# A third place in PSUM for pairs of transposed scores, behind the last maxima of the last group

**Profile.** How to read it: one execution, slowest core, us unless ns; L and a number is a source line. 1 busy time by engine, 2 the same in 40 slices (tenths; PEclk the granted TensorE clock), 3 DMA queues, 4 the chain that set the end, 5 groups by cost and what they waited for, 6 DMA issues and landing times. The chain is left out here.

```text
span 5465.4 us, 110097 instructions
## 1 busy us (share of the span) xinstructions
PE 5202.0 (95%) x44960; PEld 2137.4 (39%) x44960; DVE 5005.0 (92%) x9733; ACT 4033.4 (74%) x4877; POOL 202.1 (4%) x157
## 2 busy tenths in 40 slices
PE   8787999999999999999999999999999999999667
PEld 5453333333333333333333333333333333332345
DVE  4698999999999999999999999999999999992388
ACT  3233777777787777777777777877877777778469
POOL 2111000000000000000000000000000000000222
PEclk8998999999999999999999999999999999999778
DMA  5576003003003003011030030030030000000531
GB/s 153 166 188 129 15 7 46 7 5 48 5 6 47 6 5 48 5 25 28 7 46 6 5 48 5 6 46 7 5 48 5 7 5 6 5 7 5 152 101 49
DMA packets 196836, 206.25 MB, mean 38 GB/s; under 512 B 59375, under 2 KB 174706, under 8 KB 196270
## 3 DMA queue, kind: packets, MB, share of 16 engines
q1 hardware_dynamic: 192754, 189.67, 16.6%
q10 hardware_dynamic: 3584, 9.64, 0.6%
HBM read 119.39 MB, written 79.23 MB: 36 GB/s over the span
## 5 line engine op out<-in xcount | busy, mean ns | idle before, releaser
L941 DVE TENSOR_REDUCE tile_max<-s_ps 128x1 f32<-128x512 f32 (+1 forms) x8092 | 4344.3, 613 | 76.3 <-PE s_ps L818 69.6
L923 ACT ACTIVATE P<-st_ps 128x896 f32<-128x896 f32 x4200 | 3623.6, 914 | 948.7 <-PE st_ps L828 946.5
L828 PE MATMUL st_ps<-A,B 64*128 64x448 bf16 x16800 | 2114.3, 349 | 6.7 <-ACT P L923 0.2
L837 PE MATMUL o_ps<-P,V 128*17 128x448 f32 x16800 | 1986.9, 545 | 4.8 <-ACT P L923 4.8
L818 PE MATMUL s_ps<-B,A 63*128 63x512 bf16 (+1 forms) x8092 | 1727.0, 356 | 52.9 <-DVE tile_max L941 32.5
L818 PEld LDWEIGHTS s_ps<-B,A 63*128 63x128 bf16 x8092 | 573.2, 93 | 1751.3 <-DVE tile_max L941 1506.4
L828 PEld LDWEIGHTS st_ps<-A,B 64*128 64x128 bf16 x16800 | 1021.5, 94 | 470.4 <-ACT P L923 172.6
L837 PEld LDWEIGHTS o_ps<-P,V 128*17 128x17 f32 x16800 | 278.0, 95 | 665.7 <-issue 649.4
L1283 POOL TENSOR_TENSOR h<-h,att 112x768 f32 (+1 forms) x28 | 50.6, 1808 | 4699.1 <-DVE att L1196 4680.5
L513 DVE TENSOR_REDUCE tile_max<-s_ps 128x1 f32<-128x448 f32 x308 | 174.7, 616 | 43.4 <-PE s_ps L381 43.4
L1192 DVE RECIPROCAL rec<-c_ps 112x48 f32<-112x48 f32 x28 | 12.7, 454 | 195.9 <-PE c_ps L1135 193.0
(11 more groups left out here) (122 smaller groups left out, 1512.9 us busy)
## 6 DMA issues: line engine op xcount, KB each, us to landing
qk_scratch<-parts SPq DMA_DIRECT2D x84, 336.0 KB, 2.2
B<-qk_scratch SPq DMA_DIRECT2D x288, 98.0 KB, 8.7
A<-qk_scratch SPq DMA_DIRECT2D x288, 98.0 KB, 7.8
ctx_scratch<-ctx_sb SPq DMA_DIRECT2D x84, 224.0 KB, 1.9
cx<-ctx_scratch SPq DMA_DIRECT2D x28, 672.0 KB, 5.5
v_scratch<-v_sb SPq DMA_DIRECT2D x28, 357.0 KB, 3.6
V<-v_scratch SPq DMA_DIRECT2D x12, 816.0 KB, 14.2
pe_sb<-in_pe SPq DMA_DIRECT2D x28, 336.0 KB, 4.7
```

The costliest lines, as they stand in the source:

```text
L828: return nc.tensor.matmul(st_ps[:, r, e, 0:TILE], B[g][at, r, s, k * CHUNK:(k + 1) * CHUNK], A[g][at, r, s, it * TILE:(it + 1) * TILE], st ...
L837: mm = nc.tensor.matmul(o_ps[32 * h:32 * h + VW, 0:TILE], V[g][:, k, h, :], P[:, (g + step) % PB, h // 2, h % 2, :], start=(k == 0), stop= ...
L923: nc.scalar.activation(P[:, (g + step) % PB, r, :, :], st_ps[:, r, :, 0:TILE], ACT.Exp).then_inc(p_done, 1)
L941: nc.vector.reduce_max(tile_max[p][:, e, r, k - PORTIONS[p][0], m:m + 1], s_ps[:, bk, 0:width], axis=AX.X).then_inc(s_read, 1)
```

**Starting point.**

- time, median of 3 runs: 5459.32 us (5450.77 to 5468.8)
- profiled execution: its time / its span: 5467.3 us / 5465.4 us
- TensorE (PE) busy: 5202.0 us, 95%
- VectorE (DVE) busy: 5005.0 us, 92%
- ScalarE (ACT) busy: 4033.4 us, 74%
- L923, exponentials, 4200 of 128x896: 3623.6 us, mean 914 ns
- L828, transposed scores, 16800 matmuls: 2114.3 us, mean 349 ns
- L837, values, 16800 matmuls: 1986.9 us, mean 545 ns
- L941, maxima, 8092 tiles: 4344.3 us, mean 613 ns

**Task.**

```python
q, k, v = (split_heads(hidden_states @ W.T + b) for W, b in ...)
scores = jnp.einsum('bhid,bhjd->bhij', q, k) / jnp.sqrt(HEAD_DIM)
scores = scores + _chebyshev_bias(alphas, s, dtype)[None]
probs = jax.nn.softmax(scores, axis=-1)
ctx = jnp.einsum('bhij,bhjd->bhid', probs, v)
```

**Change tried.** In steps 93 to 174 of the last group the pairs of transposed scores go through three places in turn instead of two. The third place lies in the first two banks of what was `s_ps`, which is now the end of one tensor with `st_ps`. `PAIRS` is 2, `PER_STEP` 4, `left` is 0 in the last group alone, and `turns[1][0]` is 368, so that `THREE` is 93. The wait of a pair on `p_done` is for one exponential fewer from step 94 on, and the first pair there waits for the last copy out of the ring as well.

```diff
-        st_ps = ctx.enter_context(nc.psum_tensor("st_ps", [128, PAIRS, 2, 512], FP32))
-        s_ps = ctx.enter_context(nc.psum_tensor("s_ps", [128, SB, 512], FP32))
+        banks_ps = ctx.enter_context(nc.psum_tensor("st_s_ps", [128, 2 * PAIRS + SB, 512], FP32))
+        s_ps = banks_ps[:, 2 * PAIRS:, :]
...
+        THREE = -(-turns[len(PORTIONS) - 2][0] // PER_STEP) + 1
+
+        def pair_place(step, r, left):
+            return (PAIRS * (step - THREE) + r) % 3 if not left and step >= THREE else r
...
-            def score(g, it, k, r, e, s):
+            def score(g, it, k, r, e, s, place):
                 at = slice(e * HALF_ROWS, (e + 1) * HALF_ROWS)
-                return nc.tensor.matmul(st_ps[:, r, e, 0:TILE], B[g][at, r, s, k * CHUNK:(k + 1) * CHUNK],
+                return nc.tensor.matmul(banks_ps[:, 2 * place + e, 0:TILE], B[g][at, r, s, k * CHUNK:(k + 1) * CHUNK],
...
                         for r in range(PAIRS):
-                            pe.wait_ge(p_done, ready + r)
+                            turn_by = PAIRS * (step - THREE) + r if not left else -1
+                            if turn_by == PAIRS:
+                                pe.wait_ge(rows_done, index(n, len(PORTIONS) - 1) + 1)
+                            pe.wait_ge(p_done, ready + r - int(turn_by >= PAIRS))
                             for s in range(SETS):
                                 for e in sides:
-                                    mm = score(g, it, k, r, e, s)
+                                    mm = score(g, it, k, r, e, s, pair_place(step, r, left))
...
-                            nc.scalar.activation(P[:, (g + step) % PB, r, :, :], st_ps[:, r, :, 0:TILE], ACT.Exp).then_inc(p_done, 1)
+                            at = 2 * pair_place(step, r, left)
+                            nc.scalar.activation(P[:, (g + step) % PB, r, :, :], banks_ps[:, at:at + 2, 0:TILE], ACT.Exp).then_inc(p_done, 1)
```

**After the run.** The kernel needs nearly the same time, 0.22% less.

The kernel after takes 5447.6 us (median of 20 runs, 5440.86 to 5460.8), beside 5460.15 us (5441.95 to 5471.87) for the kernel before on the same chip. The ratio is 0.9978, with a 95% interval of 0.9972 to 0.9985: 12 us less (8 to 15 us).

The account below looks back on a forecast made before the run. The prediction took ScalarE and TensorE to share the limit behind the last group's maxima, with a gapless ScalarE capping the gain: 0.16 x 82 = 13 us, so 5459.3 - 13 = 5446 us, range 5438 to 5456 us.

Parts of the forecast that it names:

- The main cause: Last group, steps 93 to 174: the second pair waits for an exponential, delaying values and the next first pair; 1.90 us a step.
- The 0.58 us: Last group, two places: the second pair of scores waits 0.58 us for the exponential that empties its place.
- The size: Last group behind its maxima: 1.74 us a step expected, 0.16 x 82 = 13 us less in all.
- the three context copies: On the way through the last group's steps: they give up a little on top of the 13 us.
- What sets 1.74 us: Last group after the change: ScalarE alone needs 3.47 / 2 = 1.735 us a step; TensorE's shorter step, 1.74 us, almost keeps up.
- the cap of 13 us: Last group's 82 steps: a gapless ScalarE limits the gain to 82 x 0.16 = 13 us, plus little from context copies.
- wrong floor for ScalarE: Last group's steps: ScalarE alone needs 1.735 us a step, from four back-to-back exponentials in 3.47 us.
- The counter-argument: Last group: matmuls writing a third place stretch 164 exponentials by 0.05 us each, no gap closed; 5468 us, no separate chance given.
- The path to the end: Last group's stretch: the next phase reads the stored context, so the stretch lies on the path and moves forward whole.
- The new wait for VectorE's last copy: Start of the third place's use: the one new wait, for a copy VectorE finishes soon after its last maxima; nothing added.

**Why the prediction was right, and in which step it was not.**

**The main cause: right.** The prediction said that with two places the second pair of scores waits for the exponential that empties its place, that the values stand behind that pair in TensorE's order, and that the next first pair comes late for ScalarE. The kernel after with its three places kept and the old wait put back (each pair waits for the exponential two before it) took 5460.3 us beside 5459.1 us for the kernel before (ratio 1.000, 0.9989 to 1.0011), and the stretch behind the last maxima (from VectorE's last copy of the last group to the last context copy) went back from 147.1 to 159.3 us. The earlier release of a pair is the whole of the 12 us.

The loop behind it runs over two steps of the kernel before: 0.05 us from the end of an exponential to the second pair of scores, 0.49 us to the values, 0.87 us to the next first pair, 0.66 us to its exponential, and 1.73 us for two exponentials, together 3.80 us, as measured. The first line here is the next first pair: the values in front of it start at 5097.80 us, its exponential at 5099.33 us. The second line is the last values of the stretch, used below:

```profile
5098.67 0.94 PE L828 MATMUL st_ps<-A,B 64*128 64x448 bf16 x8
...
5106.65 0.95 PE L837 MATMUL o_ps<-P,V 128*17 128x448 f32 x8 [0.32 <-ACT P L923]
```

The loop was tested at both ends, with two places. Exponentials narrowed from 448 to 384 queries, 1.51 us for two, gave 3.58 us; scores made from one of their two sets of rows, 0.38 us less TensorE work in the loop, gave 3.42 us. The 0.58 us that the prediction gave as the wait of the second pair is idle time of the weight loads; the delay is the 0.31 us by which the longer step (2.05 us) exceeds the shorter (1.74 us). Its sum did not use the 0.58 us.

**The size: right, with about a microsecond missing.** It expected 1.74 us a step instead of 1.90 and 13 us in all; measured are 1.74 us and 12.17 us between the two traces. Three things account for some 0.8 us. The third place helps only from the second step of the stretch on, so one interval of 2.05 us between values is left at its start: one step fewer saves its 0.16 us. The prediction let the three context copies add a little to the gain; they took from it. The values there start 2.00 us apart, 0.26 us over the other steps, where a copy cost 0.16 us over the mean step before (25 steps from one copy to the next took 47.60 us before and 43.75 us after). And at the end the last values wait 0.62 us for ScalarE instead of 0.32 us.

**What sets 1.74 us: wrong.** It said that a gapless ScalarE alone needs 3.47 / 2 = 1.735 us a step, that TensorE can almost keep up, and that ScalarE so caps the gain at 13 us. With exponentials narrowed to 384 queries in the changed kernel, the step stayed at 1.74 us and the stretch lost 0.9 us; with full exponentials and the scores made from one of their two sets of rows, the step fell to 1.62 us and the stretch from 147.1 to 137.7 us. So TensorE sets the pace after the change, outside the three steps with a context copy. Its own step is 0.88 us from values to scores and 0.86 us from scores to values. ScalarE needs only 1.62 us, and the cap of 13 us was TensorE's. The 1.74 us in the sum had been read from TensorE's shorter step, which was the right row. That the wrong floor for ScalarE did not spoil the time is luck: it lay 0.005 us below TensorE's step.

The error was in reading the row. The records of exponentials that follow each other overlap, so four of them in 3.47 us are no measure of the distance between their starts. In the changed kernel they start 0.93 and 0.81 us apart in turn (4989.308, 4990.233, 4991.047, 4991.973 us); the longer distance has a wait for scores in it that the record does not show as idle. Where nothing holds them back, in the changed kernel with scores from one set, every one starts 0.81 us after the last (4989.55, 4990.37, 4991.17, 4991.99 us, to 0.01 us). The trace of the kernel before already had this: its four exponentials start at 5099.33, 5100.14, 5101.07 and 5101.89 us, 0.81 us apart back to back and 0.93 us in the middle, where the third starts 0.65 us behind its scores (5100.42 us), as the first does (0.66 us).

**The counter-argument: no sign of it.** It had every exponential 0.05 us longer while TensorE writes a third place. They last 916 ns in the record before and after, and where two run back to back they start 0.81 us apart in both.

**The path to the end: right.** The stretch moves forward whole: 12.17 us shorter in the trace, 12 us (8 to 15) in the medians. The new wait for VectorE's last copy leaves no gap: in the changed kernel that copy starts at 4942.14 us and takes 0.28 us, and the first pair that could wait for it loads its weights at 4945.83 us, 0.88 us behind the start of the values as in the other steps.

**What to carry to other kernels.**

Where two engines hand tiles to each other, write down the loop that the order of one engine's work makes through the other. With two places, work that stands behind a waiting tile (here the values) comes into the loop; a third place takes it out, if the banks fall free in that phase. Once the loop is gone, the pace is set by the engine with the longer step of its own, and two engines that both look full are told apart by shortening one of them, not by their busy shares.

**What the runs showed of the hardware.**

ScalarE's record hides short waits. In the changed kernel exponentials of 128x896 are recorded with 916 ns at 0.81 and 0.93 us from start to start; with scores made from one of their two sets of rows they are recorded with a mean of 1034 ns and start 0.81 us apart. Neither record has idle time in such steps. What an instruction cost here in a row of its kind was the distance between starts where nothing held it back, not its length. The Trainium skill, page "ScalarE: Activation LUTs", section What ACT_TABLE_LOAD costs, says that ACTIVATEs back to back overlap by about 93 ns. The trace of the kernel after comes near: the exponential whose successor starts 0.81 us later is recorded with 0.917 us, an overlap of 0.10 us. With scores from one set it does not: 1.03 - 0.81 = 0.22 us.

From one pair of scores to the next TensorE takes 0.38 us (5098.67 to 5099.05 in the kernel before), from a pair to the values 0.49 us (5099.05 to 5099.54): 0.11 us more, where matmuls of 64 rows in bf16 give way to matmuls of 128 rows on 17 columns in f32. In the kernel before with scores from one set, a pair to the values is 0.29 us (4993.64 to 4993.93), again about 0.10 us over half of 0.38. I had left this out of TensorE's step (1.62 instead of 1.74 us), and so expected the narrower exponentials to shorten the step of the changed kernel, which stayed at 1.74 us. The Trainium skill, page "TensorEngine Tiling (Array Packing)", section Key Properties, says that changing the tiling mode drains TensorE. The trace agrees in that the 0.11 us stands at such a change; that the drain is its cause was not tested, and the type of the operands changes at the same place.
